# Interleaving two of the four recurrences with the key and value projections and the first attention steps

## What was changed

The third batch's recurrence, and the first part of the fourth's, are woven between the key and value projections of the first pair of batches, whose weights are now split in two turns on ScalarE (keys and values, then queries) and three on VectorE. Attention steps begin after these four keys. The fourth batch is finished in steps 0 to 3, and the keys and values of the second pair are projected in steps 1 to 4, two keys in each of steps 3 and 4 through one bank; for these keys GpSimd makes the product with the sine. The split of the output weights moves from steps 0 to 3 to steps 5, 7, 9 and 11. All queries use one bank. The first four router tiles move into the last four steps, the router's logits get another bank, and products with zeros (`keep_clock`) stand in new places. A few buffers get other places. The diff below is cut to its core and shows, in this order, the common helpers, TensorE, ScalarE, VectorE and GpSimd.

```diff
-        def query_bank(u):
-            return pb[u % 2] if u < LAG else pb[0]
+        def query_place(u):
+            return KVH + u + (0 if u < KVH else 2 if u == KVH else KVH)
+        def key_place(n):
+            return n if n < KVH else 2 * KVH + n - KVH + (n - KVH) // 2
+        KEYS_AT = {3: (4, 6, 5), 4: (6, 7, 7)}
...
-            for b in range(B):
+            for b in range(2):
                 ratio_transposes(b)
                 hidden_transposes(b)
...
+            pe.wait_ge(s["hlo_done"], 2)
+            pe.wait_ge(s["hi_done"], 2)
...
+            def key_bank(n):
+                return pb[n % 2] if n < KVH else pb[1]
+            def keys(n):
+                if n >= KVH:
+                    pe.wait_ge(s["swap_done"], key_place(n - 1) + 1)
+                elif n >= 2:
                     pe.wait_ge(s["swap_done"], n - 1)
-                proj(n, pb[n % 2], H * HD + (n % KVH) * HD, n // KVH)
+                proj(n, key_bank(n), H * HD + (n % KVH) * HD, n // KVH)
+            def values(n):
...
+            keys(0)
+            values(0)
+            pe.wait_ge(s["x0_ready"], 2)
+            keep_clock(sc2[:, 1, :], 10)
+            ratio_transposes(2)
+            keys(1)
+            values(1)
+            keys(2)
+            values(2)
+            keep_clock(sc2[:, 1, :], 6)
+            hidden_transposes(2)
+            keys(3)
+            values(3)
+            pe.wait_ge(s["qkvhi_done"], 2)
             pe.wait_ge(s["qkvlo_done"], 2)
...
             def step(u, parity):
                 if within(u, 0):
-                    pe.wait_ge(s["swap_done"], KU + u - 1 if u < LAG else KU + u)
-                    proj(None, query_bank(u), (u % H) * HD, u // H)
+                    pe.wait_ge(s["swap_done"], query_place(u - 1) + 1 if u >= 1 else key_place(2) + 1)
+                    proj(None, pb[0], (u % H) * HD, u // H)
+                if u in (0, 1):
+                    keep_clock(sc2[:, 1, :], 4)
                 if u == 1:
-                    pe.wait_ge(s["vlo_done"], NT)
-                if u in (1, 2):
-                    keep_clock(pw[:, :], 4)
+                    pe.wait_ge(s["hlo_done"], 3)
+                    pe.wait_ge(s["hi_done"], 3)
+                    values(4)
+                    pe.wait_ge(s["vlo_done"], KVH)
+                    ratio_transposes(3)
                 if within(u, 2):
                     scores(u - 2, parity)
                 if within(u, 4):
                     prob_transposes(u - 4, parity)
+                if u == 5:
+                    pe.wait_ge(s["vlo_done"], NT)
+                    pe.wait_ge(s["swap_done"], key_place(KU - 1) + 1)
                 if within(u, 5):
                     weighted_values(u - 5, 1 - parity)
                 if within(u, 6):
                     project_out(u - 6)
+                if u == 2:
+                    pe.wait_ge(s["x0_ready"], B)
+                    values(5)
+                    hidden_transposes(3)
+                    pe.wait_ge(s["qkvlo_done"], 3)
+                if u == 3:
+                    pe.wait_ge(s["hlo_done"], B)
+                    pe.wait_ge(s["hi_done"], B)
+                if u in KEYS_AT:
+                    first, value, second = KEYS_AT[u]
+                    keys(first)
+                    values(value)
+                    keys(second)
+                if u >= QU + 2:
+                    route_transposes(u - QU - 2)
+                if u >= QU + 3:
+                    route_products(u - QU - 3)
             pe.wait_ge(s["zeros_ready"], 2)
-            pe.wait_ge(s["x0_ready"], B)
+            pe.wait_ge(s["x0_ready"], 3)
             attention_steps(step)
-            for i in range(NT + 1):
+            route_products(NT // 2 - 1)
+            keep_clock(pt2[:, 1, :], 10)
+            for i in range(NT // 2, NT + 1):
                 if i < NT:
                     route_transposes(i)
-                if i >= 1:
+                if i > NT // 2:
                     route_products(i - 1)
+            keep_clock(pt2[:, 1, :], 8)
...
+            squares(0)
+            normalise_rows(0)
+            exponential_of_keys(2, 0, cond_buf[0])
+            hidden_high(0)
+            split_keys_and_values()
+            exponential_of_sums(2, 0, cond_buf[0])
+            squares(1)
+            normalise_rows(1)
+            exponential_of_keys(3, 1, cond_buf[0])
+            hidden_high(1)
+            split_queries()
+            exponential_of_sums(3, 1, cond_buf[0])
+            swap_key(0)
+            v_high(0)
+            squares(2)
+            swap_key(1)
+            v_high(1)
+            normalise_rows(2)
+            swap_key(2)
+            v_high(2)
+            hidden_high(2)
+            swap_key(3)
+            v_high(3)
...
+                if u == 1:
+                    v_high(4)
+                    squares(3)
+                if u == 2:
+                    v_high(5)
+                    normalise_rows(3)
+                    hidden_high(3)
+                if u in KEYS_AT:
+                    first, value, second = KEYS_AT[u]
+                    swap_key(first)
+                    v_high(value)
+                    swap_key(second)
+                if u in OUT_WEIGHTS_AT:
+                    wo_high(OUT_WEIGHTS_AT.index(u))
...
+            for b in range(2):
+                scans(b, 0)
+                link(scans(b, 1))
+                add_terms(b)
+                invert(b)
+                mixing_ratio(b)
+                clamp_keys(b + 2)
+                first_input(b)
+            scans(2, 0)
+            link(scans(2, 1))
+            dve.wait_ge(s["qkvhi_done"], 1)
+            for c in range(C):
+                for q in range(2):
+                    low_lanes(c, q, H, H + KVH)
+            V.scalar_tensor_tensor(qkv16[:, 1, :, (H + KVH) * HD:], stage[:, :, (H + KVH) * HD:], WS, qkv16[:, 0, :, (H + KVH) * HD:],
+                                   ALU.mult, ALU.subtract).then_inc(s["qkvlo_done"], 1)
+            hidden_low(0)
+            hidden_low(1)
+            add_terms(2)
+            invert(2)
+            dve.wait_ge(s["con_in"], 16)
+            rope(0, pb[0], 0)
+            mixing_ratio(2)
+            first_input(2)
+            scans(3, 0)
+            times_sin(0)
+            v_low(0)
+            rope(1, pb[1], 1)
+            link(scans(3, 1))
+            times_sin(1)
+            v_low(1)
+            dve.wait_ge(s["qkvhi_done"], 2)
+            for c in range(C):
+                for q in range(2):
+                    last = low_lanes(c, q, 0, KVH)
+            last.then_inc(s["qkvlo_done"], 1)
+            rope(2, pb[0], 0)
+            add_terms(3)
+            times_sin(2)
+            v_low(2)
+            rope(3, pb[1], 1)
+            hidden_low(2)
+            times_sin(3)
+            v_low(3)
...
+                if u == 3:
+                    hidden_low(3)
...
+                if u == 0:
+                    invert(3)
+                    mixing_ratio(3)
+                    low_lanes(0, 0, KVH, H)
+                if u == 1:
+                    v_low(4)
+                    first_input(3)
+                    low_lanes(0, 1, KVH, H)
+                    low_lanes(1, 0, KVH, H)
+                if u == 2:
+                    low_lanes(1, 1, KVH, H).then_inc(s["qkvlo_done"], 1)
+                    v_low(5)
+                if u in KEYS_AT:
+                    first, value, second = KEYS_AT[u]
+                    rope(key_place(first), pb[1], key_place(first) % 2)
+                    v_low(value)
+                    rope(key_place(second), pb[1], key_place(second) % 2)
+                if u in OUT_WEIGHTS_AT:
+                    wo_low(OUT_WEIGHTS_AT.index(u))
...
+            def rope_sum(n, parity, dst, unit=None):
                 pool.wait_ge(s["swap_done"], n + 1)
                 G.tensor_tensor(t2[:, parity, :].rearrange("p (b n) -> p b n", b=2), t2[:, parity, :].rearrange("p (b n) -> p b n", b=2),
                                 rope_sin.rearrange("p (a n) -> p a n", a=1).to_broadcast([P, 2, S]), ALU.mult).then_inc(s["sin_done"], 1)
-                if n >= KU + 2:
-                    pool.wait_ge(s["score_done"], n - KU - 1)
-                rotated(n, parity, qr[:, parity, :])
+                if unit is not None and unit >= 2:
+                    pool.wait_ge(s["score_done"], unit - 1)
+                rotated(n, parity, dst)
...
+            recurrence_inputs(0, 0)
+            recurrence_inputs(0, 1)
+            inverse_roots(0)
+            recurrence_inputs(0, 2)
+            inverse_roots(1)
+            recurrence_inputs(0, 3)
+            inverse_roots(2)
             pool.wait_ge(s["con_in"], 16)
-            for n in range(KU):
-                rotated(n, n % 2, kT[:, n % KVH, n // KVH * PAIR:(n // KVH + 1) * PAIR])
+            for n in range(KVH):
+                rotated(n, n % 2, key_home(n))
...
+                    rope_sum(query_place(u), query_place(u) % 2, qr[:, parity, :], u)
```

(51 more changed lines are left out.)

90 lines of the change are left out of this document (36 added, 54 removed).

## What the kernel has to compute

```python
# layer 0, cond: a two-way recurrence over the 256 tokens of each of 4 batches (here r = x, k = v = fside)
ek = exp(min(k, 30));  ekv = ek * v
nf, df = forward scans of  a * decay + ekv,  b * decay + ek      # one step for each token
nb, db = the same scans, backwards
euk = exp(min(u + k, 30))
x = sigmoid(x) * (nf + nb - ekv + euk * v) / max(df + db - ek + euk, 1e-8) * (0.8 + 0.2 * tf)
# layer 0, attention: 16 query heads, 4 key heads, head size 128
h = rmsnorm(x) * ln_w
q = rope(h @ wq);  k = rope(h @ wk);  v = h @ wv
x = softmax(causal(q @ k.T / sqrt(128))) @ v @ wo + x
# layer 0, experts: 8 experts, 2 for each token
ht = rmsnorm(x) * ff_ln_w
logits = ht @ gate_w;  gates = softmax(top 2 of logits)
out = sum over the two of gate * (silu(ht @ w1[e]) * (ht @ w3[e])) @ w2[e]
...
# layer 1: the recurrence again, then a gated MLP with rows and weights rounded to fp8
```

## Baseline

| | us |
|---|---|
| median of 3 runs | 629.23 |
| lowest and highest | 627.07, 632.00 |
| the profiled execution's own time | 631.2 |
| its span in the trace | 629.4 |

### Profiler output for the unedited kernel

The page is one execution under the profiler, slowest core; times in us unless marked ns, Lnnn a source line. Parts: engine busy times, 40 slices in busy tenths (PEclk is TensorE's granted clock), DMA queues, the critical chain, the costliest instruction groups (busy, mean ns, idle before and its releaser), DMA issues.

```text
span 629.4 us, 10881 instructions
## 1 busy us (share of the span) xinstructions
PE 502.2 (80%) x3859; PEld 409.4 (65%) x3859; DVE 499.6 (79%) x978; ACT 361.4 (57%) x765; POOL 239.0 (38%) x204
## 2 busy tenths in 40 slices
PE   2011298689999999999649999999999999347884
PEld 1000143368888878887628999999999999223553
DVE  4999868688888888977446978989999899448893
ACT  3336235787777878785217547574565455437772
POOL 3244014754444435540634087442324510460011
PEclk9999999899999999999659999999999999788896
DMA  8300004050000000000259799899869852130001
GB/s 247 151 1 1 0 1 133 0 177 2 1 2 2 2 1 10 27 1 3 68 165 374 284 319 216 283 273 284 283 253 327 283 96 79 58 93 0 9 25 35
DMA packets 36530, 71.87 MB, mean 114 GB/s; under 512 B 5275, under 2 KB 21915, under 8 KB 36219
## 3 DMA queue, kind: packets, MB, share of 16 engines
q10 hardware_dynamic: 15280, 40.77, 20.1%
q1 hardware_dynamic: 18123, 22.26, 10.6%
q0 software_dynamic: 3072, 8.14, 4.9%
HBM read 66.03 MB, written 5.12 MB: 113 GB/s over the span
## 4 chain that ended last, share of the span: by engine, by line
PE 48%; DVE 29%; issue 8%; ACT 6%; DMA 3%; another core or an unknown queue 2%; POOL 1%; SPq 1%; ACTq 1%; DVEq 0%; POOLq 0%; PEldq 0%
PE pb L438 9%; PE pw L438 8%; PE sc L479 6%; PE pt L632 5%; PE po L438 4%; PE pb L632 4%; PE sc L632 4%; PE pt L490 3%; DVE areg L1227 2%; DVE areg L1572 2%; DVE areg L1213 2%; DVE areg L1211 2%; DVE breg L1284 1%; DMA wreg<-in_L_ffn_w 1%
## 5 line engine op out<-in xcount | busy, mean ns | idle before, releaser
L1785 POOL TENSOR_TENSOR breg<-breg,con 128x512 f32<-128x512 f32 x32 | 40.6, 1268 | 80.4 <-ACT breg L883 80.4
L438 PE MATMUL pb<-areg,wreg 128*128 128x512 f16 x240 | 58.7, 381 | 2.0 <-ACT breg L883 1.9
L438 PE MATMUL pw<-areg 128*128 128x256 f16 x406 | 56.5, 273 | 1.3 <-DVE areg L1579 1.3
L891 ACT ACTIVATE breg<-breg,mx 128x128 f32<-128x128 f32 (+1 forms) x128 | 56.6, 445 | 1.6 <-DVE mx L1335 1.6
L1004 ACT CAST areg<-areg 128x512 f16<-128x512 f32 (+1 forms) x46 | 25.8, 564 | 50.2 <-DVE areg L1565 49.2
L479 PE MATMUL sc<-areg,breg 128*128 128x128 f32 (+1 forms) x256 | 48.9, 335 | 5.5 <-DVE mx L1335 4.3
L632 PE MATMUL pb<-areg,wreg 128*128 128x128 f32 x448 | 52.7, 275 | 0.6 <-issue 0.6
L632 PEld LDWEIGHTS pb<-areg,wreg 128*128 128x128 f32 x448 | 51.3, 192 | 0.9 <-issue 0.8
L632 PE MATMUL pt<-areg,wreg 128*128 128x128 f32 x424 | 49.9, 275 | 1.2 <-DMA wreg<-in_L_ffn_w 1.2
L632 PE MATMUL sc<-areg,wreg 128*128 128x128 f32 x416 | 49.7, 275 | 0.3
L632 PEld LDWEIGHTS pt<-areg,wreg 128*128 128x128 f32 x424 | 48.5, 192 | 1.5 <-DMA wreg<-in_L_ffn_w 1.4
(11 more groups left out here) (258 smaller groups left out, 1286.6 us busy)
## 6 DMA issues: line engine op xcount, KB each, us to landing
wreg<-in_L_ffn_w ACTq DMA_DIRECT2D x40, 896.0 KB, 6.4
wreg<-in_L_ffn_w SPq DMA_DIRECT2D x14, 896.0 KB, 10.9
ys_dram<-areg ACTq DMA_DIRECT2D x23, 128.0 KB
wreg<-in_L_ffn_wq SPq DMA_DIRECT2D x1, 2048.0 KB, 9.5
wreg<-in_L_ffn_wo SPq DMA_DIRECT2D x1, 2048.0 KB, 8.3
areg<-in_fside_BxSxS ACTq DMA_DIRECT2D x4, 256.0 KB, 5.7
x_in<-in_x SPq DMA_DIRECT2D x4, 256.0 KB, 4.2
h_dram<-areg SPq DMA_DIRECT2D x8, 128.0 KB
```

The source lines that it names most:

```text
L438: last = nc.tensor.matmul(bank, w(a), m(b), start=first and k == 0, stop=final and k == 2)
L891: last = nc.scalar.activation(pr[:, parity, b, o:o + w], pr[:, parity, b, o:o + w], ACT.Exp, bias=mx[:, parity, k:k + 1], scale=-1.0, accu ...
L1785: G.tensor_tensor(t2[:, parity, :].rearrange("p (b n) -> p b n", b=2), t2[:, parity, :].rearrange("p (b n) -> p b n", b=2), rope_sin.rearr ...
```

## Forecast, written ahead of the run

VectorE was taken to set the pace from the third recurrence to 75 us, the keys' waits until step 7, TensorE from step 8. Saving 14 us before step 7 and 1 in the router gave 629.2 - 15 = 614 us, between 607 and 622.

## On the chip

The kernel now needs 1.6% less time.

| | before | after |
|---|---|---|
| median, us | 629.12 | 619.21 |
| lowest and highest, us | 626.01, 636.89 | 615.95, 620.31 |
| executions | 10 | 10 |
| span of the profiled execution, us | 629.4 | 617.8 |

The ratio of the times is 0.9837, with a 95% interval of 0.9811 to 0.9863: 1.63%, or 10.2 us of 629, faster (the two medians alone are 9.9 us apart). The slowest execution of the kernel before, 636.89 us, counts as a slow one and is not in the ratio. The prediction had said 614 us, between 607 and 622.

A forecast was written before the change was run, and what follows sets the result against it.

The forecast's parts named there:

- the router: Behind attention, to the logits' copy: half the router's tiles move into the last steps, zero matmuls may hold the clock; 1 us saved.
- VectorE's work: Third recurrence to attention step 7: about 78 us of VectorE work before the change, about 71 us left after it.
- VectorE's idle time: Among the keys, 75 to 140.04 us: VectorE idle 15 us, gaps that the third and fourth recurrences would fill.
- the new waits: Before step 7: 9 us allowed for waits from batch 3's chain and from two keys a step sharing one bank.
- the postponed splits: Three 1.31 us splits of the output weights go to later steps; 2 us allowed for them.
- the last batch's chain: Attention steps 0 to 3: batch 3's transposes, squares, root and copies run inside them, part of the 9 us allowed.
- two keys in one bank: Two keys a step share one bank, so projections, rotations and copies follow one another; part of the 9 us allowed.
- its sentence on a slower end: First five steps each 6 us over the allowance, TensorE at the lower clock: step 7 near 156, kernel about 644; slower 0.04.
- the keys' chain: From 75 to 140.04 us, waits through keys one by one: projection 1.46 us, rotation, copies of the halves, sine product 0.68.

## Review

### Why the prediction held, and what it had wrong

**The outcome is the sum of three parts, and the interleaving is about 40 to 50% of it.** Moving only the splits of the output weights from attention steps 0 to 3 to steps 5, 7, 9 and 11 made the kernel before 0.45% faster (2.8 us; interval 0.20 to 0.70%). With the change's router added it was 1.01% (6.3 us; 0.68 to 1.35%); by the medians, 4.95 us. The whole change is 1.63% (10.2 us; 1.37 to 1.89%), or 9.9 us by the medians. So the splits gave 2.8 us, the router 2.1 to 3.5 us, and 3.9 to 5 us are left for the interleaving of the recurrences with the keys, values and first queries, together with the sine products given to GpSimd. The interleaving does not need these products: with them put back on VectorE the whole change took 615.93 to 618.05 us, while without the interleaving, and with the products on GpSimd, the kernel took 618.39 to 620.55 us on the same chip. The zeros in new places and the single bank of the queries were not taken apart from the interleaving.

**Right: VectorE's work.** The prediction counted about 78 us of VectorE work from the third recurrence to step 7, and about 71 us of it after the change; the traces have 77.80 and 71.44. It took three splits off at 1.31 us each, 3.9 us, and with the splits moved alone this piece was 3.9 us shorter. That the two agree is in part luck: the chain there went through ScalarE's half of a split (1.06 us) too, which the prediction did not count.

**Right in kind: VectorE's idle time gets filled.** With splits and router moved, but no interleaving, VectorE worked 73.20 us up to step 7 and was idle for 18.34; with the interleaving added, and the sine products on VectorE in both, it worked 72.81 and was idle for 14.06, and the piece went from 91.54 to 86.87 us. These are single traces, in which 1 to 2 us can be the clock; the times of the executions named above agree in direction.

**Wrong in size: the new waits.** The prediction let VectorE be idle for 9 us in this piece, added 2 us for the postponed splits, and so expected step 7 at 126 us, 14 us earlier. In the trace of the whole change VectorE was idle for 17.46 us, and step 7 came at 133.27, 6.8 us earlier. This is the term that was too small: also in the three kernels that vary the whole change VectorE was idle for 14.06 to 15.03 us. The prediction had named the reasons, the last batch's chain inside steps 0 to 3 and two keys in one bank, and priced them too low: 12.95 us of the 17.46 lie in steps 3 to 6, between 98.96 and 133.27 us.

**Between a fifth and a half of the missing 7 us is TensorE's clock.** The forecast had the lower clock only in its sentence on a slower end. In the whole change TensorE waits 3.45 us in step 2 and 3.50 us in step 4, and behind the second wait twelve projection products take 5.30 us, at a granted clock of 0.50, the lower of its two levels (1.2 GHz). With products with zeros in these waits, and TensorE's other work unchanged, the granted clock from 98.5 to 125 us rose from 0.81 to 1.00, the twelve took 2.76 us, and the piece up to step 7 was 3.4 us shorter. The Trainium skill says of TensorE ("TensorE: Matmul & The Clock Gate", Part 1, on the clock gate) that "the default state is throttled, and activity releases the throttle"; these two traces agree, 5.30 against 2.76 us for the same products. But one execution's clock differs from another's: the kernel with the sine products back, without added zeros, had the query behind step 2's wait in 1.46 instead of 2.10 us and the twelve in 4.45, and the zeros are only 1.4 us better than that. The direction is shown, the size is 1.4 to 3.4 us. Ahead of step 1's query TensorE waits 5.22 us and its six products take 2.74; no zeros were put there.

**The rest stays open; the keys' chain is where it lies in the trace.** With the zeros the piece is still 3.9 us longer than the 81.7 us that were forecast. Two keys in a step share a bank, and from one's projection to the other's it takes 6.25 us in step 4. With the first key's projection, rotation and copies brought right behind the query the distance was 6.72 us: the wait went from VectorE's queue to GpSimd's sum and ScalarE's queue. Step 7 began 2.9 us earlier there, but the clock of that execution explains all but 0.75 us or less. Zeros in the waits left the distance at 6.26. No second bank was tried.

**Too small: the router.** The prediction gave it 1 us. From residual to logits it went from 9.72 to 7.17 us, with the granted clock at 1.00 instead of 0.69 (the 0.60 of the prediction is that of 300 to 320 us, which reaches beyond this stretch), and from the logits to the first expert product from 19.05 to 18.41; the last attention steps, with four router tiles in them, grew by 0.6 us (step 7 to residual 160.43 and 161.04). That is 2.6 us net. With the splits alone moved, and the router unchanged, the first of these stretches took 9.19 us, so some 0.5 us of the 2.6 can be one execution against another. How much of the rest is the clock, and how much the tiles moved, was not taken apart.

**The postponed splits cost little.** The 2 us that the sum allowed for them can't be found: from step 7 to the residual, where three of the four now stand, it took 0.18 us more with the splits alone (160.43 to 160.61).

The sum by the traces: 6.8 at step 7, less 0.6 in the last steps, 2.5 in the router and 0.6 behind it are 9.35 us at the first expert product, where 15 were forecast. The prediction's range held because it was drawn wide enough on this side: at step 7 the saving was 7 us short of the forecast, and what came close again was the router, 1.6 us better than forecast, and by luck of the two traces 2.25 us behind the first expert product that no edit explains.

### What to carry to other kernels

Filling an engine's idle time with work from another stage saves less than the idle time that it fills, where the stage that receives the rest has waits of its own: here VectorE's idle time went from 18.3 to 14.1 us at equal work, and 9 had been hoped for. To see it, compare two kernels in which the engine has the same work. Before and after alone (17.9 and 17.5 us idle) looked as if nothing had been filled, because the change also took work away and one trace had a slower clock. Look first for small work that stands in a serial chain by its place in a queue alone: four splits, moved by one line on two engines, gave 2.8 of the 10.2 us. Where TensorE has to wait behind an interleaving, price the products behind the wait at the lower clock, here up to 5.30 instead of 2.76 us for twelve.

### What the runs showed of the hardware that had not been expected

The same twelve products with zeros, at the same place and with the same instructions before them, took 5.12, 5.28, 4.96 and 3.67 us in four kernels that do not differ up to there; one execution's clock rises earlier than another's. The Trainium skill notes the same on its page "TensorE: Matmul & The Clock Gate" (Part 1): the number of products that run at the lower clock varies from run to run of one kernel. The clock falls differently too: six projection products behind a wait of 3.45 us took 2.10 us (granted clock 0.68), and behind the same wait in the traces of two other kernels, 3.16 and 3.11 us long there, 1.46 us (1.00 in the first of them). Differences of 1.3 to 2.2 us between single traces are no evidence by themselves here: 2.2 us is what lay at step 7 between the whole change and the kernel with the sine products back, whose ratios are 0.9837 and 0.9838.
